# Edge loop of a graph block: node tests once a unit, one wide product, equal scatter bands

### What does this kernel compute?

```python
MUL = 128
x0, x1 = _lin_irreps(x0, x1, W_up0, W_up1)
h = edge_feats
for W in (W_mlp1, W_mlp2, W_mlp3):
    h = SILU_2MOM * jax.nn.silu(h @ W / jnp.sqrt(jnp.float32(W.shape[0])))
tpw = h @ W_mlp4 / jnp.sqrt(jnp.float32(W_mlp4.shape[0]))
w1, w2, w3, w4 = jnp.split(tpw, 4, axis=-1)
s0 = x0[sender]
s1 = x1[sender]
y0 = edge_attrs[:, 0:1]
y1 = edge_attrs[:, 1:4]
p1 = w1 * s0 * y0
p2 = (w2 * s0)[:, :, None] * y1[:, None, :]
p3 = w3[:, :, None] * s1 * y0[:, None, :]
p4 = w4 * jnp.einsum('eum,em->eu', s1, y1) / SQRT3
m0 = jnp.concatenate([p1, p4], axis=-1)
m1 = jnp.concatenate([p2, p3], axis=1)
msg0 = jax.ops.segment_sum(m0, receiver, num_segments=num_nodes)
msg1 = jax.ops.segment_sum(m1, receiver, num_segments=num_nodes)
```

### Which lines change?

VectorE tests the nodes of all eight edge rows of a unit in one operation (`in_node`), and multiplies the tests with the factors once for two halves (`hot_pair`), between the narrow product and the wide one. The two wide products of a half become one over 1536 elements; the weights of the second row of edges lie in another order for that. The ten sums are spread over the four scatter bands as 320 columns each (before 384, 256 + 128, 256 and 256; the sum that all bands share is split), by seven matmuls a row of edges instead of five. The adjacency products of two halves follow one another. The matmuls that open a block's sums write two columns instead of all.

```diff
+    BAND = QUANTITIES * MUL // 4
+    BAND_AT = (0, 2 * BAND, 3 * BAND, BAND)
...
                     dve.wait_ge(record_loaded, s * 16 + 16)
+                    nodes = iota_nodes[:, bass.ds(b * BLOCK, GRAIN)]
+                    dve.wait_ge(hot_pair_ready, s * 2)
+                    nc.vector.tensor_tensor(in_node, nodes.unsqueeze(1).to_broadcast([P, HALVES * 2, GRAIN]),
+                                            record_rows_of[k][:, :, Y:Y + 1].to_broadcast([P, HALVES * 2, GRAIN]), ALU.is_equal)\
+                        .then_inc(in_node_ready, 1)
                     for q in range(HALVES):
                         dve.wait_ge(scatter_done, s * 4 + q + 1)
-                        nodes = iota_nodes[:, bass.ds(b * BLOCK, GRAIN)]
-                        for j in range(2):
-                            last = nc.vector.scalar_tensor_tensor(hot_y[q][:, j, :, :], nodes.unsqueeze(1).to_broadcast([P, Y, GRAIN]),
-                                                                  record[k][q][:, j, Y:Y + 1],
-                                                                  record[k][q][:, j, 0:Y].unsqueeze(2).to_broadcast([P, Y, GRAIN]),
-                                                                  ALU.is_equal, ALU.mult)
-                        last.then_inc(hot_y_ready, 1)
                         dve.wait_ge(gathered[q], s * 32)
                         dve.wait_ge(weights_done, s * 4 + q + 5)
...
-                        nc.vector.tensor_tensor(prod[q][:, :, 0:2, :], w[:, :, 0:2, :], s0, ALU.mult)
-                        nc.vector.tensor_tensor(prod[q][:, :, 5:8, :], s1, w[:, :, 2:3, :].to_broadcast([P, 2, 3, MUL]), ALU.mult)
-                        nc.vector.tensor_tensor(prod[q][:, :, 2:5, :], s1, w[:, :, 3:4, :].to_broadcast([P, 2, 3, MUL]), ALU.mult)\
+                        nc.vector.tensor_tensor(prod[q][:, :, 0:2, :], w12, s0, ALU.mult)
+                        if q % 2 == 0:
+                            rows_of = slice(2 * q, 2 * q + 4)
+                            dve.wait_ge(scatter_done, s * 4 + q + 2)
+                            dve.wait_ge(in_node_ready, s)
+                            nc.vector.tensor_tensor(hot_pair[q // 2], in_node[:, rows_of, :].unsqueeze(2).to_broadcast([P, 4, Y, GRAIN]),
+                                                    record_rows_of[k][:, rows_of, 0:Y].unsqueeze(3).to_broadcast([P, 4, Y, GRAIN]), ALU.mult)\
+                                .then_inc(hot_pair_ready, 1)
+                        s1 = sent[q][:, :, MUL:D].rearrange("p j (m u) -> p j m u", u=MUL).unsqueeze(2).to_broadcast([P, 2, 2, 3, MUL])
+                        nc.vector.tensor_tensor(prod[q][:, :, 2:8, :].rearrange("p j (c m) u -> p j c m u", c=2),
+                                                w34.unsqueeze(3).to_broadcast([P, 2, 2, 3, MUL]), s1, ALU.mult)\
                             .then_inc(products_done, 1)
...
-                nc.tensor.matmul(msg_psum[k], zeros16[:, 0:P], zeros16[:, 0:3 * MUL], start=True, stop=False, skip_group_check=True)
-                nc.tensor.matmul(adj_psum[k], zeros16[:, 0:P], zeros16[:, 0:NT * STEPS], start=True, stop=False, skip_group_check=True)
+                for fresh in (msg_psum[k], adj_psum[k]):
+                    nc.tensor.matmul(fresh[:, 0:2], zeros16[:, 0:P], zeros16[:, 0:2], start=True, stop=False, skip_group_check=True)
...
-                        pe.wait_ge(gathered[q], s * 32)
-                        pe.wait_ge(step_ready, s * 4 + q + 5)
-                        for j in range(2):
-                            last = nc.tensor.matmul(adj_psum[k], hot_low[q][j], hot_step[q][:, j, :, :].rearrange("p a n -> p (a n)"),
-                                                    start=False, stop=True, skip_group_check=True)
-                        last.then_inc(adjacency_counted, 1)
+                        for other in (q, q + 1) if q % 2 == 0 else ():
+                            pe.wait_ge(gathered[other], s * 32)
+                            pe.wait_ge(step_ready, s * 4 + other + 5)
+                            for j in range(2):
+                                last = nc.tensor.matmul(adj_psum[k], hot_low[other][j], hot_step[other][:, j, :, :].rearrange("p a n -> p (a n)"),
+                                                        start=False, stop=True, skip_group_check=True)
+                            last.then_inc(adjacency_counted, 1)
                         pe.wait_ge(products_done, s * 4 + q + 5)
...
-                            scatter(3, 0, slice(0, 3), slice(5, 8))
-                            scatter(0, 1, slice(0, 2), slice(1, 3))
-                            scatter(1, 2, slice(0, 2), slice(1, 4, 2))
-                            scatter(2, 3, slice(0, 2), slice(1, 5, 3))
-                            last = scatter(0, 0, slice(2, 3), slice(0, 1))
+                            scatter(3, 0, 0, BAND, in_row[:, 5 * MUL - BAND:5 * MUL])
+                            scatter(0, 1, 0, 2 * MUL, p[:, 1:6:4, :])
+                            scatter(1, 2, 0, 2 * MUL, p[:, 1:7:5, :])
+                            scatter(2, 3, BAND - 2 * MUL, 2 * MUL, p[:, 1:8:6, :])
+                            scatter(0, 0, 2 * MUL, BAND - 2 * MUL, in_row[:, 2 * MUL:5 * MUL - BAND])
+                            scatter(1, 0, 2 * MUL, BAND - 2 * MUL, in_row[:, 0:BAND - 2 * MUL])
+                            last = scatter(2, 0, 0, BAND - 2 * MUL, in_row[:, BAND - 2 * MUL:MUL])
                         last.then_inc(scatter_done, 1)
```

More of the change, by code:

```diff
@@ L286, in graph_block_kernel @@
                   for k in range(2)]
-        hot_y = [edge_space2.take(2 * Y * GRAIN).rearrange("p (j y n) -> p j y n", j=2, y=Y) for q in range(HALVES)]
+        record_rows_of = [unit_record[k].rearrange("p (e k) -> p e k", k=REC) for k in range(2)]
+        in_node = edge_space2.take(HALVES * 2 * GRAIN).rearrange("p (e n) -> p e n", n=GRAIN)
+        hot_pair = [edge_space2.take(4 * Y * GRAIN).rearrange("p (e y n) -> p e y n", e=4, y=Y) for c in range(2)]
+        hot_y = [hot_pair[q // 2][:, q % 2 * 2:q % 2 * 2 + 2, :, :] for q in range(HALVES)]
         hot_low = [[sent[q][:, j, D:].bitcast(BF16) for j in range(2)] for q in range(HALVES)]
@@ L290, in graph_block_kernel @@
         block_steps = [edge_space2.take(NT * STEPS).rearrange("p (a n) -> p a n", a=NT) for k in range(2)]
-        msg_stage = [edge_space2.take(3 * MUL) for k in range(2)]
+        msg_stage = [edge_space2.take(BAND) for k in range(2)]
         adj_stage = [edge_space2.take(NT * STEPS).rearrange("p (a n) -> p a n", a=NT) for k in range(2)]
@@ L307, in ea_bank @@
             return psum[:, 2 * RING, 0:P]
-        msg_psum = [psum[:, k, 0:3 * MUL] for k in range(2)]
+        msg_psum = [psum[:, k, 0:BAND] for k in range(2)]
         adj_psum = [psum[:, 2 + k, 0:NT * STEPS] for k in range(2)]
@@ L377, in graph_block_kernel @@
         sender_stored = sem("sender_stored")
-        reach_ready = sem("reach_ready")
-        row_sum_ready = sem("row_sum_ready")
+        reach_and_sum_ready = sem("reach_and_sum_ready")
+        REACHED, ROWS_SUMMED = 1, 2
         reach_max_ready = sem("reach_max_ready")
@@ L393, in graph_block_kernel @@
         block_steps_ready = sem("block_steps_ready")
-        hot_y_ready = sem("hot_y_ready")
+        hot_pair_ready = sem("hot_pair_ready")
+        in_node_ready = sem("in_node_ready")
         adjacency_counted = sem("adjacency_counted")
@@ L789, in message_stores @@
         def message_stores(eng, b, k):
[L791 to L795, removed]
+            for g, at in enumerate(BAND_AT):
+                eng.dma_start(msg_dram[bass.ds(b * BLOCK, BLOCK), at:at + BAND],
+                              msg_stage[k][g * GRAIN:g * GRAIN + BLOCK, :]).then_inc(msg_stored[k], 16)
         def mlp_loads(eng, part):
@@ L840, in late_loads @@
                 if n == 3:
-                    for j in range(2):
-                        sp.dma_start(w_mlp4[HID * j:HID * j + HID, :], A["L0_gnn_W_mlp4"]).then_inc(loads["w_out"], 16)
+                    sp.dma_start(w_mlp4[0:HID, :], A["L0_gnn_W_mlp4"]).then_inc(loads["w_out"], 16)
+                    for c in range(2):
+                        sp.dma_start(w_mlp4[HID:2 * HID, c * 2 * MUL:(c + 1) * 2 * MUL], A["L0_gnn_W_mlp4"][:, (1 - c) * 2 * MUL:(2 - c) * 2 * MUL])\
+                            .then_inc(loads["w_out"], 16)
                     for k in range(2):
@@ L1099, in _ @@
                 if n == 10:
-                    pool.wait_ge(reach_ready, 1)
+                    pool.wait_ge(reach_and_sum_ready, REACHED)
                     nc.gpsimd.partition_all_reduce(reach_all, reach, P, RMAX).then_inc(reach_max_ready, 1)
@@ L1705, in spans @@
                     nc.vector.tensor_reduce(reach[:, 0:NB], touch[:, 0, :, :], AX_X, ALU.max)
-                    nc.vector.tensor_reduce(reach[:, NB:], touch[:, 1, :, :], AX_X, ALU.max).then_inc(reach_ready, 1)
```

(43 more changed lines are left out.)

### What did one profiled run look like?

One profiled execution on the slowest core, in us unless ns is written; L12 is line 12 of the kernel. 1 busy time (PEld: TensorE's weight loads), 2 busy tenths in 40 slices (PEclk: granted clock), 3 DMA queues, 4 the chain that ended last, 5 costly groups with the idle time before them and its releaser, 6 DMA issues.

```text
span 2095.3 us, 42893 instructions
## 1 busy us (share of the span) xinstructions
PE 2015.3 (96%) x14030; PEld 1498.4 (72%) x14031; DVE 1384.9 (66%) x2758; ACT 1122.1 (54%) x2414; POOL 555.7 (27%) x595
## 2 busy tenths in 40 slices
PE   7899999999999998999999999997999999989998
PEld 4444444444444458899999999996797888879997
DVE  3311799999999977566666666666513446566665
ACT  6532244444444434577777777775343322477775
POOL 3101377777777753300000000004000000310000
PEclk9999999999999998899999999999999999979999
DMA  6653488888888877746304400044500200310000
GB/s 223 220 179 111 115 234 236 237 238 238 234 241 239 234 237 301 264 181 234 128 20 181 181 20 20 20 181 162 203 11 10 91 21 21 103 59 5 17 11 19
DMA packets 141889, 297.51 MB, mean 142 GB/s; under 512 B 28925, under 2 KB 70662, under 8 KB 137191
## 3 DMA queue, kind: packets, MB, share of 16 engines
q1 hardware_dynamic: 97133, 159.26, 21.6%
q0 software_dynamic: 36512, 130.30, 20.8%
q10 hardware_dynamic: 8154, 6.74, 1.0%
HBM read 242.08 MB, written 54.17 MB: 141 GB/s over the span
## 4 chain that ended last, share of the span: by engine, by line
PE 91%; DVE 3%; DMA 2%; ACT 2%; issue 1%; POOL 1%; DVEq 0%; POOLq 0%; ACTq 0%
PE psum L2715 16%; PE psum L2565 12%; PE psum L2528 9%; PE psum L2896 5%; PE psum L2706 4%; PE psum L2707 4%; PE psum L2705 4%; PE psum L2759 4%; PE psum L2750 3%; PE psum L2553 3%; PE psum L2790 3%; PE psum L2780 3%; PE psum L2859 2%; PE psum L2861 2%; PE psum L2860 2%; PE psum L2426 2%
## 5 line engine op out<-in xcount | busy, mean ns | idle before, releaser
L1126 POOL DMA_INDIRECT big_b<-sender_table,wide x360 | 400.1, 1111 | 179.2 <-issue 101.7
L2565 PEld LDWEIGHTS psum<-big_b,wide 128*32 128x32 f32 x3600 | 165.3, 109 | 192.6 <-issue 110.4
L1317 ACT ACTIVATE wide<-wide 128x290 bf16<-128x290 f32 x360 | 168.5, 527 | 213.1 <-PE psum L2565 153.5
L2715 PEld LDWEIGHTS psum<-xn_T,big_b 128*128 128x128 f32 x2048 | 263.0, 191 | 20.0
L2565 PE MATMUL psum<-big_b,wide 128*32 128x256 f32 (+2 forms) x3600 | 269.9, 387 | 0.0
L2715 PE MATMUL psum<-xn_T,big_b 128*128 128x128 f32 x2048 | 264.5, 275 | 0.0
L2528 PE MATMUL psum<-w_mlp,wide 64*128 64x512 f32 x728 | 205.2, 641 | 5.6 <-DVE big_b L1833 4.0
L1439 ACT ACTIVATE xn_T<-psum,table 128x128 f32<-128x128 f32 x368 | 135.8, 369 | 85.0 <-PE psum L2715 85.0
L1833 DVE TENSOR_TENSOR big_b<-big_b,psum 128x768 f32<-128x768 f32 x180 | 168.6, 937 | 0.0
L1832 DVE TENSOR_TENSOR big_b<-big_b,psum 128x768 f32<-128x768 f32 x180 | 168.1, 934 | 0.0
L2005 DVE TENSOR_TENSOR hid_lo<-xn_T,hid_hi 128x128 fp32r<-128x128 f32 x368 | 107.3, 292 | 63.1 <-ACT hid_hi L1439 61.1
(11 more groups left out here) (524 smaller groups left out, 4316.7 us busy)
## 6 DMA issues: line engine op xcount, KB each, us to landing
big_a<-in_L_ffn_W SPq DMA_DIRECT2D x12, 2048.0 KB, 13.7
big_b<-in_L_ffn_W SPq DMA_DIRECT2D x12, 2048.0 KB, 14.3
wide<-in_L_ffn_W SPq DMA_DIRECT2D x8, 2048.0 KB, 23.9
wide<-edge_hidden SPq DMA_DIRECT2D x91, 128.0 KB
edge_hidden<-wide SPq DMA_DIRECT2D x21, 512.0 KB, 3.1
tokens_sorted<-zeros SPq DMA_DIRECT2D x29, 256.0 KB, 3.5
adj_dram<-big_a SPq DMA_DIRECT2D x1, 6400.0 KB, 21.0
adj_in<-adj_dram SPq DMA_DIRECT2D x2, 3200.0 KB
```

Source lines behind the costliest of these rows:

```text
L1126: nc.gpsimd.indirect_dma_start(out=sent[q][:, j, :], out_offset=None, in_=sender_table, in_offset=bass.IndirectOffsetOnAxis(ap=record[k][q ...
L1317: last = nc.scalar.activation(hot_step[q][:, j, :, :], block_steps[k], ACT.Sign, bias=record[k][q][:, j, Y + 1:Y + 2])
L2565: return nc.tensor.matmul(msg_psum[k].rearrange("p (c u) -> p c u", u=MUL)[bands[g], cols, :], hot_y[q][:, j, y, :], p[:, of, :], start=Fa ...
L2715: last = nc.tensor.matmul(psum[:, f % UP_BANKS, 0:P], ew1[a][:, c, f * P:f * P + P], tile_T[:, c, :], start=(c == 0), stop=(c == C - 1))
```

### What were the times without the change?

| what | before |
|---|---|
| profiled execution, span | 2095.3 us |
| TensorE busy (PE) | 2015.3 us, 96% |
| VectorE busy (DVE) | 1384.9 us, 66% |
| ScalarE busy (ACT) | 1122.1 us, 54% |
| GpSimd busy (POOL) | 555.7 us, 27% |
| scatter matmuls, first and last start | 237.2 and 768.4 us |
| granted TensorE clock, 260 to 760 us | 1.00 |
| DMA share, 300 to 700 us | 0.82 to 0.84 |

### What was expected?

The prediction took VectorE and TensorE, in a close race, to bound the edge loop, with TensorE staying ahead after the change. VectorE's saving of 37 us, less some 9 us for delayed gathers, gave 2068 us, range 2050 to 2096.

### Did it help?

New time over old: 0.9839, so faster.

The kernel takes 2065.77 us after the change (median of 4 runs, 2063.1 to 2066.32) where 2094.8 us stand for the kernel before (4 runs): a ratio of 0.9839, 95% interval 0.9805 to 0.9874. A few single runs of several kernels here, the one before included, lie some 20 to 24 us above their others (three of ten in one experiment); the ratio of that experiment is drawn up by them, so medians and loop lengths are read beside the ratios.

What follows compares the result with a forecast made beforehand.

Steps and rivals of the forecast that it cites:

- The main cause: Edge loop, 400 to 500 us: VectorE always busy, TensorE 99.16 of 100 us; a gain on one alone is stopped.
- VectorE's saving: Edge loop: cheaper masked factors and merged wide products save about 0.82 us a unit, 37 us in 45 units.
- The masked factors: VectorE, edge loop: eight cost 2.1 us a unit; one test and two products instead cost 1.54.
- TensorE did not stay ahead: Edge loop: the claim was that TensorE, with a shorter scatter, stays ahead of VectorE, whose gain then reaches the end.
- The merged product: VectorE, edge loop: merging two 768-wide products into one saves 0.07 us in each half.
- The bands: TensorE's scatter: 320 columns in each band instead of a longest of 384 saves about 0.2 us a half.
- The pairing of the adjacency products: TensorE, edge loop: paired adjacency products give some more gain beside the scatter's; no size of its own.
- The narrow zeroing: TensorE, edge loop: shorter zeroing gives some more gain beside the scatter's; no size of its own.
- The deduction for GpSimd: Edge loop: gathers delayed by new SBUF-only products can eat part of the gain; some 9 us taken off.
- The rival that would have made it slower: Edge loop: products amid gathers hold GpSimd 1.97 us a unit, 12.4 us instead of 11.8, 2122 us; slower 0.08.

### Why was the prediction right, and which steps of it missed?

**The main cause stands.** The time went down because VectorE and TensorE, the two engines that held the edge loop at one pace, were both made faster by 0.8 us a unit. The forecast was that the edge loop is a close race of VectorE and TensorE, and that a gain on one alone would be stopped by the other. With the new VectorE work and the old TensorE work the kernel took 2097.9 us, with the old VectorE work and the new TensorE work 2097.3 us, against 2097.52 us before: nothing from either half. With both it takes 2065.77 us against 2094.8, a ratio of 0.9839. In the first case VectorE waited 22.8 us of 400 for weights, in the second TensorE 20.6 us for products. Merging operations on VectorE and levelling the scatter's bands are two halves of one gain.

**VectorE's saving was sized right.** The forecast added it up to 0.82 us a unit of four halves, 37 us in 45 units. From one turn of the adjacency to the next a unit of VectorE took 11.77 us before and takes 10.95 in most units after, 0.82 less. The masked factors are 0.56 of it: with them alone put back into each half the unit took 11.51 us, and the loop was 21.6 us longer. The loop itself became 33.9 us shorter (531.3 to 497.4), 3 us less than 37. In the profiled executions VectorE never waited ahead of the loop's last half before the change, and after it 1.9 us in all, mostly for gathers.

**TensorE did not stay ahead.** This is the step that missed: the forecast held that TensorE, with a shorter scatter, would have time to spare. By its starts it needs 11.01 us a unit after the change and needed 11.79 before, level with VectorE both times. What the forecast left out is the end of a block, 1.88 us from the start of the last scatter to the next block's first adjacency product, where a scatter inside a block takes 1.23. So what is added to TensorE is paid in full: 0.20 us a unit more, 9 us in 45 units, with the adjacency products of each half apart again, made the loop 11.6 us longer.

**The merged product was sized about right.** The forecast, 0.07 us a half, took half of the fixed part of an operation because neighbours overlap. Splitting the product again made the loop 12.4 us longer over 180 halves, 0.069 us each, and a unit of VectorE took 11.21 us instead of 10.95, 0.065 a half. The Trainium skill's page Vector Engine (DVE) Microarchitecture Reference, section 5.2, Measured stream behaviour on trn2, puts an instruction's fixed cost at about 75 ns after queue overlap and a column at 1.0417 ns. By that page the estimate for the split would be 13.5 us; the trace's 512-wide and 1536-wide products, 0.60 and 1.67 us from start to start, give 1.04 ns an element and about 65 ns beside, so it nearly agrees.

**The bands behaved as forecast.** A scatter was to become 0.2 us shorter, and its seven narrow matmuls a row of edges were to hide behind the bands: inside a block it fell from 1.43 to 1.23 us from start to start; at a block's end nothing of this was left (1.86 and 1.88 us to the next adjacency product). With the old bands put back alone the loop was 22 us longer and the kernel took 2090.31 us. The pairing of the adjacency products, which the forecast named only as some more, was needed too: without it and the narrow zeroing the median was 2072.92 us and the loop 11.6 us longer.

**The narrow zeroing missed.** It was counted as a gain. With bands of 320 columns, a block's end takes 1.88 us in the mean whether the two matmuls write 2 columns each or 320 and 290: the narrow ones leave TensorE idle for 0.18 us behind them.

**The deduction for GpSimd was too large.** The forecast took 9 us off because gathers would be delayed by VectorE's products and delay it in turn. VectorE waited only 1.1 us of 400 for gathers. That the median still came within 3 us of the forecast 2068 us is in part luck: the profiled loop's saving fell 3 us short of the sum, a third of what was taken off, and the medians lie 29.0 us apart where the two profiled loops differ by 33.9; runs that spread over 3 to 7 us leave open how much of that is scatter.

**The rival that would have made it slower did not occur.** It held that an operation of VectorE with both operands in SBUF stops GpSimd for its full length wherever it falls, so that products placed between the gathers' starts would cost 1.97 us a unit. The trace shows it only where such an operation runs just behind the gather's start. The timeline after the change has both cases:

```profile
502.95 0.99 POOL L1132 DMA_INDIRECT big_b<-sender_table,wide  x1 [0.30 <-DVE big_b L1845]
503.17 0.68 DVE L1841 TENSOR_TENSOR wide<-wide 128x512 f32<-128x512 f32 x1
...
514.12 0.68 DVE L1841 TENSOR_TENSOR wide<-wide 128x512 f32<-128x512 f32 x1
...
514.22 1.46 POOL L1132 DMA_INDIRECT big_b<-sender_table,wide  x1 [0.30 <-issue]
...
518.59 1.71 POOL L1132 DMA_INDIRECT big_b<-sender_table,wide  x1 [0.30 <-issue]
518.65 0.43 DVE L1816 TENSOR_TENSOR big_a<-wide 128x280 f32 x1
519.01 0.41 DVE L1825 TENSOR_TENSOR wide<-table,wide 128x256 f32<-128x256 f32 x1
```

The gather at 502.95 us had run for 0.22 us when the factors began, and took its usual 0.99. The one at 514.22 began inside them and ended 0.88 us after they did; the one at 518.59, with the turn of the adjacency 0.06 us behind its start and the node test behind that, ended 0.88 us after the test. From 300 to 700 us, 69 gathers after the change met such an operation 0.12 us after their own start and took 1.15 us in the mean; all others took 1.00, also those that met one later. Worked out from these means that is 0.3 us a unit, not 1.97. Before the change it was 124 of 272 at 1.30 us. How many starts are met depends on where the operations fall as well as on their number: with the wide product in two and the same factors it was 27 of 284.

### What carries over to other kernels?

When two engines are both over 99% busy in a loop, add up each one's steps from start to start and change both at once; trying one at a time shows no gain for either, and good halves would be thrown away. Take an engine's slack from the sum of its starts over a whole turn of the loop, its end included, and not from its busy share: 96% looked like 0.4 us to spare in each unit here, and there was none. In column bands that run side by side, the longest band is the price: moving 64 columns from it to the others bought 0.20 us a half at the cost of two more matmuls for each row of edges.

### What did the runs show of the hardware?

- An indirect gather issued by GpSimd is delayed by a VectorE operation with both operands in SBUF only if that operation is running just after the gather's start; it then ends 0.88 us after the operation (the last one, where two follow each other). The Trainium skill's page SBUF — State Buffer, section Who interferes with whom, says that a VectorE instruction with two SBUF inputs contends with a GpSimd instruction that reads SBUF. The trace agrees for the start of the gather; in the rest of its 1.00 us it showed no delay.
- Two TensorE zeroing matmuls of 2 columns gave the same block's end as those of 320 and 290, with bands of 320 columns: 1.88 us from the start of the last scatter to the next adjacency product, in the mean.
- After the change these ends took about 1.69 and 2.08 us in turn, and 0.39 us of them in the mean is idle time of TensorE for which the profile shows no wait.
- Twenty-eight records of scatter matmuls in four bands pass in 1.23 us inside a block, twenty in 1.43: their number did not set the time, the longest band did.
